# Spectral half of a two-part kernel: gate products as three products of the rounded format, gate sums on GpSimd, transposes back one group later

## The diff under test

The gate weights are rounded once to fp32r (`gate_hi`), and what the rounding leaves out is kept beside them (`gate_lo`). For each group ScalarE's copy out of PSUM now writes fp32r (`amp_hi`), and VectorE subtracts it from PSUM (`amp_lo`). Each fp32 product becomes three fp32r products that accumulate in the same bank: hi x hi, hi x lo, lo x hi. The sum of the two sigmoids moves from VectorE to GpSimd, in place. TensorE turns a group back three steps after it turned it, where it was two; VectorE's order is now: subtraction of group q, multiplications of group q-3.

```diff
-                for q in range(G17 + 2):
+                for q in range(G17 + 3):
                     if q < G17:
                         if q >= 2:
-                            pe.wait_ge(ampT_ready, b * G17 + (q - 1))
+                            pe.wait_ge(ampT_low, b * G17 + (q - 1))
...
                     if 1 <= q <= G17:
                         g = q - 1
                         n = 512 if g < GROUPS else 256
-                        pe.wait_ge(ampT_ready, b * G17 + (g + 1))
+                        pe.wait_ge(ampT_low, b * G17 + (g + 1))
...
-                        for w, bank in ((wh, 2), (wl, 3)):
-                            mm = pe.matmul(ps[:, bank + 2 * (g % 2), 0:n], w[:, :], work[:, g % 2, 0:n],
-                                           start=True, stop=True)
+                        high, low = amp_hi[:, g % 2, 0:n], amp_lo[:, g % 2, 0:n]
+                        for k in range(2):
+                            out = ps[:, 2 + k + 2 * (g % 2), 0:n]
+                            pe.matmul(out, gate_hi[:, k, :], high, start=True, stop=False)
+                            pe.matmul(out, gate_hi[:, k, :], low, start=False, stop=False)
+                            mm = pe.matmul(out, gate_lo[:, k, :], high, start=False, stop=True)
                         mm.then_inc(gate_mm, 1)
-                    if q >= 2:
-                        g = q - 2
+                    if q >= 3:
+                        g = q - 3
                         pe.wait_ge(gsum_ready, b * G17 + (g + 1))
...
             act.activation(wf_hi[:, :, :, :], wf_full[:, :, :, :], ACT.Copy).then_inc(wf_hi_ready, 1)
+            for k, w in enumerate((wh, wl)):
+                act.activation(gate_hi[:, k, :], w[:, :], ACT.Copy).then_inc(gate_hi_ready, 1)
...
-                    act.activation(work[:, q % 2, 0:n], ps[:, q % 2, 0:n], ACT.Copy).then_inc(ampT_ready, 1)
+                    act.activation(amp_hi[:, q % 2, 0:n], ps[:, q % 2, 0:n], ACT.Copy).then_inc(ampT_ready, 1)
...
                     if g >= 2:
-                        act.wait_ge(gsum_ready, b * G17 + (g - 1))
+                        act.wait_ge(gT_mm, b * G17 + (g - 1))
                     for k in range(2):
                         ins = act.activation(work[:, 2 + 2 * (g % 2) + k, 0:n], ps[:, 2 + 2 * (g % 2) + k, 0:n],
                                              ACT.Sigmoid, bias=bias[:, k:k + 1])
...
+            dve.wait_ge(gate_hi_ready, 2)
+            for k, w in enumerate((wh, wl)):
+                dve.tensor_tensor(gate_lo[:, k, :], w[:, :], gate_hi[:, k, :].bitcast(FP), ALU.subtract).then_inc(gate_w_ready, 1)
...
-                for q in range(G17 + 2):
-                    if 1 <= q <= G17:
-                        g = q - 1
-                        n = 512 if g < GROUPS else 256
-                        dve.wait_ge(sig_ready, b * G17 + (g + 1))
-                        if g >= 2:
-                            dve.wait_ge(gT_mm, b * G17 + (g - 1))
-                        dve.tensor_tensor(work[:, 6 + g % 2, 0:n], work[:, 2 + 2 * (g % 2), 0:n],
-                                          work[:, 3 + 2 * (g % 2), 0:n], ALU.add).then_inc(gsum_ready, 1)
-                    if q >= 2:
-                        g = q - 2
+                for q in range(G17 + 3):
+                    if q < G17:
+                        n = 512 if q < GROUPS else 256
+                        dve.wait_ge(ampT_ready, b * G17 + (q + 1))
+                        if q >= 2:
+                            dve.wait_ge(gate_mm, b * G17 + (q - 1))
+                        dve.tensor_tensor(amp_lo[:, q % 2, 0:n], ps[:, q % 2, 0:n], amp_hi[:, q % 2, 0:n].bitcast(FP),
+                                          ALU.subtract).then_inc(ampT_low, 1)
+                    if q >= 3:
+                        g = q - 3
                         dve.wait_ge(gT_mm, b * G17 + (g + 1))
...
             def image(b, last):
+                for g in range(G17):
+                    n = 512 if g < GROUPS else 256
+                    one, other = work[:, 2 + 2 * (g % 2), 0:n], work[:, 3 + 2 * (g % 2), 0:n]
+                    pool.wait_ge(sig_ready, b * G17 + (g + 1))
+                    pool.tensor_tensor(one, one, other, ALU.add).then_inc(gsum_ready, 1)
+
                 pool.wait_ge(t_mm, b * 32 + 32)
```

More of the change, by code:

```diff
@@ L83, in spectral_block @@
         rowspec = sb("rowspec", [P, P, C])
+        work_at = sb.at
         work = sb("work", [P, 8, 512])
+        amp_hi = Place(nc, "f_", work_at)("amp_hi", [P, 2, 512], FR)
+        amp_lo = Place(nc, "f_", work_at + 6 * 2048)("amp_lo", [P, 2, 512], FR)
         edge = sb("edge", [P, 4, C])
@@ L91, in spectral_block @@
         bias = sb("bias", [P, 3])
+        gate_hi, gate_lo = sb("gate_hi", [P, 2, P], FR), sb("gate_lo", [P, 2, P], FR)
         wf_hi = sb("wf_hi", [P, POS, 3, C], FR)
@@ L129, in spectral_block @@
         folded = sem("f_folded")
+        gate_hi_ready, gate_w_ready, ampT_low = sem("f_gate_hi_ready"), sem("f_gate_w_ready"), sem("f_ampT_low")
         f_mm, sq_ready, spec_ready, ss_ready, amp_ready = (
@@ L309, in image @@
                     mm.then_inc(f_mm, 1)
-                for q in range(G17 + 2):
+                for q in range(G17 + 3):
                     if q < G17:
                         if q >= 2:
-                            pe.wait_ge(ampT_ready, b * G17 + (q - 1))
+                            pe.wait_ge(ampT_low, b * G17 + (q - 1))
                         if q == 0:
                             pe.wait_ge(spec_ready, b * G17 + 14)
+                            pe.wait_ge(gate_w_ready, 2)
                         if q < GROUPS:
@@ L343, in image @@
                             mm = pe.transpose(ps[:, 6 + g % 2, k * P:(k + 1) * P],
-                                              work[:, 6 + g % 2, k * P:(k + 1) * P], ident[:, :])
+                                              work[:, 2 + 2 * (g % 2), k * P:(k + 1) * P], ident[:, :])
                         mm.then_inc(gT_mm, 1)
```

## What the kernel has to compute

```python
f = jnp.fft.fftshift(jnp.fft.fft2(transpose(x)))          # over H and W
amp, phase = jnp.abs(f), jnp.angle(f)                      # then channels last
gate_h = sigmoid(jnp.einsum('bhwc,cd->bhwd', amp, w_h) + b_h)
gate_l = sigmoid(jnp.einsum('bhwc,cd->bhwd', amp, w_l) + b_l)
mod_amp = amp * gate_h + amp * gate_l
rec = mod_amp * (cos(phase) + 1j * sin(phase))
spatial = jnp.real(ifft2(ifftshift(rec)))
conv = conv3x3(spatial, w_f) + b_f                         # 128 -> 128 channels, SAME
out = layernorm(swish(conv) + x) * gamma + beta
...                                                        # then a Mamba-2 block over quads, untouched
```

## The kernel as it stood

| what | value |
|---|---|
| time, median of 3 runs | 4025.79 us (4022.35 to 4028.6) |
| profiled execution | 4029.66 us, its span 4027.8 us |
| busy over the span: TensorE / VectorE / ScalarE / GpSimd | 92% / 88% / 78% / 68% |
| gate stage of image 0 | about 98 to 147 us of the span |
| stretch 98 to 154 us: busy TensorE / VectorE / ScalarE / GpSimd | 51.10 / 45.15 / 31.28 / 0.00 us, granted clock 0.91 |
| GpSimd operation on 128x512 fp32 (line 710) | mean 1283 ns |
| VectorE operation on 128x512 fp32 with a PSUM operand (line 527) | mean 682 ns |
| VectorE sum of two gates, 128x512 fp32 in SBUF (line 611) | mean 674 ns |
| ScalarE in the gate stage: copy (line 425), one sigmoid (line 436) | mean 585 ns, 671 ns |

### Its profile

One profiled execution on the slowest core, in us unless ns is written; L12 is line 12 of the kernel. 1 busy time (PEld: TensorE's weight loads), 2 busy tenths in 40 slices (PEclk: granted clock), 3 DMA queues, 4 the chain that ended last, 5 costly groups with the idle time before them and its releaser, 6 DMA issues. The chain is left out here.

```text
span 4027.8 us, 94690 instructions
## 1 busy us (share of the span) xinstructions
PE 3694.0 (92%) x32455; PEld 2747.0 (68%) x32455; DVE 3553.2 (88%) x8904; ACT 3152.0 (78%) x4936; POOL 2744.9 (68%) x2777
## 2 busy tenths in 40 slices
PE   6988888798888947999999999999999999999998
PEld 4787588768857845666666666666666666666665
DVE  6787778687877857999999999999999999999997
ACT  4445635554564547999999999999999999999997
POOL 4068108604830656888888888888888888888886
PEclk9999999999999978999999999999999999999999
DMA  2033014202400221111111111111111111111110
GB/s 98 15 104 125 12 43 129 83 2 91 132 30 15 85 79 39 40 44 42 39 39 42 42 42 39 39 44 42 39 39 44 41 40 39 39 44 42 39 39 27
DMA packets 215019, 206.18 MB, mean 51 GB/s; under 512 B 14384, under 2 KB 149296, under 8 KB 214832
## 3 DMA queue, kind: packets, MB, share of 16 engines
q1 hardware_dynamic: 214832, 203.70, 15.6%
HBM read 136.55 MB, written 67.11 MB: 51 GB/s over the span
## 5 line engine op out<-in xcount | busy, mean ns | idle before, releaser
L1440 DVE TENSOR_TENSOR g_mmat<-g_emat,g_ps 128x1024 f32<-128x1024 f32 x512 | 619.6, 1211 | 1.6 <-PE g_ps L1097 1.6
L1280 ACT ACTIVATE g_emat<-g_ps 128x1024 f32<-128x1024 f32 x512 | 496.4, 1021 | 88.8 <-PE g_ps L1125 87.3
L1383 DVE SCALAR_TENSOR_TENSOR g_acc<-g_ps,g_conv_w,g_acc 128x504 f32<-128x504 f32 (+1 forms) x768 | 559.2, 728 | 1.1 <-ACT g_tap L1248 1.0
L966 POOL TENSOR_TENSOR g_acc<-g_acc,g_tap 128x508 f32<-128x508 f32 x384 | 488.7, 1273 | 15.6 <-DVE g_acc L1383 3.3
L1122 PE MATMUL g_ps<-g_rz,g_l 128*128 128x512 f32 x1024 | 393.0, 465 | 0.0
L240 PE MATMUL f_ps<-f_s_hi,f_wf_hi 128*128 128x256 f32 x1152 | 362.3, 314 | 4.9 <-DVE f_s_lo L516 4.9
L451 ACT ACTIVATE f_s_hi<-f_ps 128x384 fp32r<-128x384 f32 x256 | 125.8, 491 | 279.9 <-PE f_ps L228 274.9
L692 POOL MEMSET f_s_hi<- 128x192 f32 x4 | 1.0, 259 | 497.6 <-PE f_ps L358 497.6
L241 PE MATMUL f_ps<-f_s_lo,f_wf_hi 128*128 128x256 f32 x1152 | 328.1, 285 | 0.0
L242 PE MATMUL f_ps<-f_s_hi,f_wf_lo 128*128 128x256 f32 x1152 | 327.7, 284 | 0.0
L1079 PE MATMUL g_ps<-g_ut,g_wz 128*128 128x512 f32 x512 | 272.0, 613 | 43.7 <-DVE g_ygt L1456 43.7
(11 more groups left out here) (193 smaller groups left out, 12351.9 us busy)
## 6 DMA issues: line engine op xcount, KB each, us to landing
f_xt<-in_x_cols SPq DMA_DIRECT2D x32, 1024.0 KB, 5.7
f_xres<-in_x SPq DMA_DIRECT2D x128, 256.0 KB, 2.8
z<-f_zout SPq DMA_DIRECT2D x128, 256.0 KB, 2.0
g_zin<-z SPq DMA_DIRECT2D x128, 256.0 KB, 2.8
g_zres<-z SPq DMA_DIRECT2D x128, 256.0 KB, 2.9
out<-g_outb SPq DMA_DIRECT2D x128, 256.0 KB, 2.0
f_wf_raw<-in_w_f SPq DMA_DIRECT2D x1, 576.0 KB, 7.3
g_wx<-in_in_proj_t SPq DMA_DIRECT2D x1, 192.0 KB, 2.4
```

The lines of the kernel that those rows point to most:

```text
L966: pool.tensor_tensor(acc[:, j, :, 1:], acc[:, j, :, 1:], tap1[:, j, :, 0:P - 1], ALU.add).then_inc(add_p[j], 1)
L1280: act.activation(emat[:, g, :].rearrange("p (b n) -> p b n", b=2), ps[:, D_BANK[g]:D_BANK[g] + 2, :], ACT.Exp).then_inc(e_a[g], 1)
L1383: dve.scalar_tensor_tensor(out=acc[:, j, :, k:], in0=four(ps[:, bank, :])[:, :, 0:P - k], scalar=conv_w[:, j, 3 - k:4 - k], in1=acc[:, j, ...
L1440: dve.tensor_tensor(mmat[:, g, :].rearrange("p (h n) -> p h n", h=HEADS), emat[:, g, :].rearrange("p (h n) -> p h n", h=HEADS), ps[:, CB, ...
```

## A guess before measuring

TensorE bounds the gate stage at 2.59 us a group, then VectorE; 2.38 us a group saves 12.6 us, and filling less start and weights' preparation brings it near 14 us: 4012 us, between 4002 and 4023 us.

## Timing with the edit

Change in run time: -0.23%.

The changed kernel takes 4016.40 us, median of 10 runs (4007.24 to 4022.95); the kernel before, measured beside it, 4024.51 us (4022.35 to 4028.6). The ratio is 0.9977 with a 95% interval of 0.9967 to 0.9987: 0.23% faster, 8 us where 14 us were forecast. The profiled execution of the changed kernel took 4022.95 us (span 4019.9 us), the longest of its ten. That of the kernel before took 4029.66 us (span 4027.8 us), which is above its ten as well, and the two spans differ by 7.9 us.

The account below looks back on a forecast made before the run.

Parts of the forecast that it names:

- The limit passed to VectorE: Gate stage: TensorE falls from 2.59 to 2.27 us a group, so VectorE, at 2.33 us or little more, sets the pace.
- the loop of copy, subtraction, products and sigmoids: Gate stage: with only two buffers it adds latency, 2.38 us a group; if longer than two groups, 2.75 us.
- The exchange of VectorE's sum for a subtraction: Gate stage: VectorE loses a sum of 0.67 us and gains a subtraction out of PSUM of 0.68 us a group.
- The pace term: Gate stage: a group falls from 2.59 to 2.38 us, 0.21 us over 60 groups, 12.6 us saved.
- The filling: Gate stage's start: early subtractions gain up to 1 us an image; longer chain and weights' preparation take back 1 to 2 us.
- The sum: Whole kernel: the pace's 12.6 us with the filling's gain and the costs taken back, near 14 us less.
- The strongest rival, GpSimd slowing VectorE: Gate stage: GpSimd's additions slow VectorE's multiplications, a group takes 2.75 us, the kernel 4035 us; slower was given 0.08.

## Looking back

### Why the forecast was right in its direction and too large in its size

**The main cause of the gain is the pace of the gate stage, which the fp32r products set free.** The pace was held by TensorE, which spent 1.72 us on two fp32 products and 0.87 us on eight transposes, 2.59 us a group. With three fp32r products for each, the group takes 2.44 us. The stage from the first multiplication to its end is 12.0 us shorter over four images (165.16 to 153.15 us). That the products carry the gain was shown by putting the fp32 products back, and with them ScalarE's plain copy, with the rest of the change in place: the group went back to 2.59 us, VectorE waited 0.63 us in each, and the kernel's time was not to be told from that of the kernel before (ratio 0.9994, interval 0.9985 to 1.0004). In the traces the whole gate stage, filling and run, takes 200.1 us before, 198.1 us with the fp32 products put back and 190.4 us in the changed kernel, so the products are worth 7.7 of its 9.6 us. The Trainium skill says (FP8 and Floating Point Precision, TensorE Precision Notes) that a true FP32 product takes four passes through the array. The traces agree for time: an fp32 product of 512 columns took 0.86 us, and an fp32r one 0.23 to 0.24 us.

**The limit passed to VectorE: right.** The forecast said that VectorE, at 2.33 us or a little more, would hold the group after the change. It is busy for 31.00 of 31.00 us in the steady part. With the product of the weights' remainder left out, four products a group instead of six, TensorE lost about 0.47 us of work a group and waited 0.37 us on VectorE, and the group stayed at 2.43 us. That edit also shortened the loop of copy, subtraction, products and sigmoids over its two buffers, which the forecast named as another possible limit, so the loop doesn't set the pace either.

**The exchange of VectorE's sum for a subtraction: right.** The forecast had VectorE lose a sum of 0.67 us and gain a subtraction of 0.68 us. With the sum of the two gates back on VectorE, the group took 3.01 us and the kernel 4038.95 us, 0.4% slower than before the change (ratio 1.0039, 1.0027 to 1.0050). Start to start, the subtraction that fp32r needs costs VectorE as much as the sum that it gives away (0.60 and 0.60 us), so without the move the fp32r products overload the engine that was next in line.

**The pace term: 12.6 us forecast, 12.0 us measured, and the closeness is luck.** The forecast took 0.21 us a group over 15 groups and 4 images. It allowed 0.05 us a group for latency and came to 2.38 us. There was no latency: VectorE never waits in the steady part. Instead its two multiplications go from 1.74 us, read where little else ran, to 1.85 us in the full stream, and the group takes 2.44 us. The saving is 0.15 us a group, and only 12 of the 15 distances between groups run at this pace. That is 7.4 us over four images, as the run with the fp32 products put back shows (160.51 us, against 153.15 us in the changed kernel). The other 4.7 us come from the end of the stage, which the forecast didn't count: with the sum on GpSimd and the later turn back, but still with fp32 products, the part from the first multiplication on was already 160.51 us instead of 165.16 us. There VectorE's last three distances between groups are 2.38, 1.78 and 1.78 us, where they had been 2.59, 2.38 and 2.07 us. One term was too large and one was missing. The rule to take along: an engine's floor read from a quiet stretch can be too low for a busy one, here by 0.11 us in 1.74 us.

**The filling: the step that failed.** The forecast gave each image up to 1 us, because VectorE's first subtractions run while it waited before, and took 1 to 2 us for the longer chain and the weights' preparation. Its sum of 14 us, less the 12.6 us of the pace, books a net gain of 1.4 us. Measured, the filling grew by 2.4 us over four images (34.92 to 37.29 us). At a like granted clock (0.80 to 0.81) it grew from 8.48 to 8.90 us an image, 1.7 us over four; the other 0.7 us go with two fillings instead of one at 0.66 to 0.68. VectorE's idle time there was worth nothing. The subtraction lies on the way to the first product: TensorE waits on it, and starts 1.44 us after ScalarE's first copy (97.95 to 99.39 us), where before the change it started after 0.71 us (97.45 to 98.16 us). And VectorE's first multiplication waits for TensorE, which turns the first group back behind the third group's products, 1.7 us after GpSimd had the sum ready (104.99 to 106.66 us). With the turn back at two steps again, the filling was 29.95 us, 7.3 us less. But then a group took 2.62 us, as TensorE waited on GpSimd's addition, the run was 168.62 us, and the time came out the same (4017.00 against 4016.40 us; the intervals overlap).

**The sum.** The forecast's sum was 14 us and the measured change 8 us. In the profiled spans, which differ by 7.9 us, the filling makes 3.8 us of the 6 us between them (1.4 us booked as a gain, 2.4 us lost), the run 0.6 us, and 1.7 us lie in the rest of the span. These 1.7 us are not traced to the change: the rest differed by up to 18 us between runs.

**The strongest rival, GpSimd slowing VectorE: it didn't.** With GpSimd's addition cut from 512 to 32 columns (1286 to 252 ns) the group was still 2.44 us. The Trainium skill (SBUF — State Buffer, Who interferes with whom) says that a VectorE instruction with at most one SBUF input, outside the two-port modes, doesn't contend with GpSimd. Both VectorE operations of the stage have one operand in PSUM, and the trace agrees.

**Left open.** What lengthens the multiplications from 1.74 to 1.85 us wasn't isolated. It isn't GpSimd. The second multiplication and what follows it start about 0.93 us apart with four or six fp32r products a group and 0.87 us apart with TensorE nearly idle. With fp32 products the pair's own records cover 1.95 us, with fp32r products 1.99 to 2.02 us. That points to TensorE's fp32r stream, but no run took this alone. It is also open which of the two other parts of the change shortens the end of the stage.

### What to carry to other kernels

Where two engines are within a tenth of each other, relieving the first is worth only the distance to the second (here 0.15 of the 0.22 us that TensorE's products saved), and a relief that loads the second must be paid for by moving something off it. An extra stage of delay in a software pipeline buys pace and costs filling each time the pipeline is started: here 1.8 us an image (1.5 us where the fillings had a granted clock of 0.77 and 0.81) against 0.18 us a group. Inside the stage of 16 groups that was a gain of 8.1 us, but the kernel's time didn't show it (4017.00 without the extra delay, 4016.40 us with it). Idle time of an engine in a filling isn't a place to hide work unless that engine is what the filling waits for.

### What the runs showed of the hardware that I had not expected

The part of the program that hardly any edit touched was not constant: outside the gate stage the profiled spans had 3811 to 3830 us. Roughly, it goes with the clock that TensorE was granted over the span: 3829.5 us at 0.974 in the changed kernel, 3827.8 us at 0.975 in the kernel before, 3820.0 us at 0.978 with the turn back at two steps. Executions of one and the same kernel before ran from 4010.86 us (granted clock 0.979 over the span) to 4030.03 us (0.975). Such a swing is larger than the effect of the change, so the effect shows only in medians over many runs, or in the trace of the stage itself. Two executions with different edits shouldn't be compared by their spans where the edit is worth 10 us.

The stage alone doesn't say what the kernel gains either. With the sum back on VectorE the stage was 34.0 us longer than in the changed kernel, but the median of the kernel only 22.5 us. With the turn back at two steps the stage was 8.1 us longer and the median 0.6 us. If the stage was as long in the other executions as in the profiled one, about 11 and 7.5 us came back outside it. What ties the rest of the program to the stage was not isolated.

At the lower level the fp32r products of 512 columns start 0.43 us apart and at the upper one 0.23 us. So a product in a filling at the lower level costs nearly twice what it costs in the steady part. With a third of the products left out, fillings at a clock of 0.78 to 0.81 fell from 8.9 to 7.8 us.
